# An LSTM over 128 steps: chunks of 4 steps instead of 8, the residual sum on VectorE, weights split in the matrix's own order

**Profile.** One profiled execution on the slowest core, in us unless ns is written; L12 is line 12 of the kernel. 1 busy time (PEld: TensorE's weight loads), 2 busy tenths in 40 slices (PEclk: granted clock), 3 DMA queues, 4 the chain that ended last, 5 costly groups with the idle time before them and its releaser, 6 DMA issues.

```text
span 767.2 us, 30130 instructions
## 1 busy us (share of the span) xinstructions
PE 708.6 (92%) x12712; PEld 332.4 (43%) x12712; DVE 511.8 (67%) x1681; ACT 314.3 (41%) x834; POOL 74.2 (10%) x154
## 2 busy tenths in 40 slices
PE   1798999999998999999998999989999899999996
PEld 0354444444443444444443444434444344444442
DVE  7986767676765767557765676757676576756654
ACT  2753444444442443443433434424444344444332
POOL 0000111110010101001010010101110011101101
PEclk9999999999999999999998999999999899999999
DMA  8901120202012020301202012120302102020100
GB/s 340 252 4 28 30 56 25 57 1 63 20 27 56 27 55 0 81 2 27 55 27 56 0 31 52 27 56 8 75 0 54 30 0 55 0 56 0 28 17 15
DMA packets 54259, 34.44 MB, mean 45 GB/s; under 512 B 3392, under 2 KB 53184, under 8 KB 53184
## 3 DMA queue, kind: packets, MB, share of 16 engines
q1 hardware_dynamic: 54208, 33.90, 17.2%
HBM read 25.49 MB, written 8.39 MB: 44 GB/s over the span
## 4 chain that ended last, share of the span: by engine, by line
PE 50%; issue 27%; DVE 17%; ACT 3%; POOL 2%; DMA 0%; POOLq 0%; SPq 0%; DVEq 0%
PE gates L651 27%; PE gates L644 22%; DVE h_part L530 3%; DVE h_part L518 2%; ACT if_act L349 2%; DVE h L526 2%; DVE hT L522 1%; PE gates L685 1%; DVE fc L502 1%; ACT tc L358 1%; DVE x_max L429 1%; DVE ig L504 1%; DVE c L508 1%; POOL out_buf L277 1%; DVE wx_max L413 1%
## 5 line engine op out<-in xcount | busy, mean ns | idle before, releaser
L651 PE MATMUL gates<-wh_part,hT 128*32 128x512 f16 x6144 | 368.4, 387 | 29.2 <-DVE hT L522 19.5
L644 PE MATMUL gates<-wx_part,x_part 128*32 128x512 f16 x6144 | 356.6, 382 | 21.7 <-ACT wx_part L315 19.6
L651 PEld LDWEIGHTS gates<-wh_part,hT 128*32 128x32 f16 x6144 | 153.8, 98 | 221.3 <-DVE hT L522 57.5
L644 PEld LDWEIGHTS gates<-wx_part,x_part 128*32 128x32 f16 x6144 | 166.0, 98 | 193.0 <-issue 26.9
L349 ACT ACTIVATE if_act<-gates,unscale 128x256 f32<-128x256 f32 x128 | 60.5, 473 | 373.9 <-PE gates L651 373.9
L502 DVE TENSOR_TENSOR fc<-if_act,c 128x128 f32<-128x128 f32 x128 | 37.4, 292 | 166.6 <-ACT if_act L349 153.2
L277 POOL TENSOR_TENSOR out_buf<-h,x_res 128x128 f32<-128x128 f32 x128 | 65.9, 518 | 550.0 <-DVE h L526 452.1
L518 DVE SCALAR_TENSOR_TENSOR h_part<-tc,h_scale,o_act 128x64 f16<-128x64 f32 x254 | 67.2, 264 | 30.8 <-ACT tc L358 30.8
L338 ACT ACTIVATE gates<-bias_units,seed_scale 128x512 f32<-128x512 f32 x120 | 80.7, 673 | 3.3 <-DVE seed_scale L410 3.3
L530 DVE SCALAR_TENSOR_TENSOR h_part<-h,h_scale,h_part 128x128 f16<-128x128 f32 x127 | 78.7, 619 | 4.5
L358 ACT ACTIVATE tc<-c 128x64 f32<-128x64 f32 x256 | 60.5, 308 | 51.2 <-DVE c L508 51.2
(11 more groups left out here) (62 smaller groups left out, 136.4 us busy)
## 6 DMA issues: line engine op xcount, KB each, us to landing
x_raw<-in_x_dram SPq DMA_DIRECT2D x64, 128.0 KB, 2.7
x_res<-in_x_dram SPq DMA_DIRECT2D x64, 128.0 KB, 3.1
out_dram<-out_buf SPq DMA_DIRECT2D x60, 128.0 KB, 2.5
wx_raw<-in_L_cond_Wx_dram SPq DMA_DIRECT2D x4, 1024.0 KB, 7.2
wh_raw<-in_L_cond_Wh_dram SPq DMA_DIRECT2D x4, 1024.0 KB, 11.8
out_dram<-out_buf SPq DMA_DIRECT2D x8, 64.0 KB, 1.8
bias_units<-in_L_cond_b_dram SPq DMA_DIRECT2D x4, 64.0 KB, 6.1
h_in<-in_cond_dram SPq DMA_DIRECT2D x4, 16.0 KB, 4.6
```

Source lines behind the costliest of these rows:

```text
L644: last = nc.tensor.matmul(gates[Q * j:Q * j + Q, s % PB, :], x_part[:, a, s % PB, m, :], wx_part[:, b, m, j, :], start=False, stop=False, ...
L651: last = nc.tensor.matmul(gates[Q * j:Q * j + Q, s % PB, :], hT[:, s % 2, a, m, :], wh_part[:, b, m, j, :], start=False, stop=stop, skip_g ...
```

**Old kernel.**

| | before |
|---|---|
| median of three runs (lowest to highest) | 768.39 us (765.55 to 768.52) |
| the profiled execution's own time | 769.05 us |
| its span | 767.2 us |
| granted TensorE clock, mean of the span | 0.981 |
| TensorE matmuls | 708.6 us busy (92%), 12712 |
| VectorE | 511.8 us busy (67%), 1681 |
| ScalarE | 314.3 us busy (41%), 834 |
| GpSimd | 74.2 us busy (10%), 154 |
| chain that ended last | PE 50%, issue 27%, DVE 17%, ACT 3%, POOL 2% |

**Computes.**

```python
def step(carry, xw_t):                 # xw = x @ Wx + b
    prev_h, prev_c = carry
    a = xw_t + prev_h @ Wh             # x (32, 128, 512), Wx and Wh (512, 2048), all f32
    i, f, o = (jax.nn.sigmoid(a[:, n * H:(n + 1) * H]) for n in range(3))
    g = jnp.tanh(a[:, 3 * H:])
    next_c = f * prev_c + i * g
    next_h = o * jnp.tanh(next_c)
    return (next_h, next_c), next_h
# h0 = cond_1024 (32, 512), c0 = 0; 128 steps in order
return x + h_of_all_steps
```

**Patch.** Chunks of x become 4 steps long, so the bodies of VectorE and ScalarE hold 8 steps and TensorE's holds 4; the x product runs three steps ahead instead of seven, in four PSUM banks, with a fifth for matmuls of zeros. The high and low parts of x are made in pieces of 2 steps instead of 4, the maximum and the transpose of a chunk in one operation each instead of two. GpSimd keeps only the reductions of maxima; VectorE adds h to x after the transposes of a step. The parts of the weights keep the order of the matrix and are cut into contiguous pieces; TensorE reads the columns of a block by a strided view. The first chunk gets its scale in a path of its own, the sums of magnitudes that bound the weights are shared differently between ScalarE and VectorE, and there are fewer matmuls of zeros while the first step waits for its weights.

```diff
-CH = 8
+CH = 4
 BODY = 2 * CH
-PB = 8
-PIECE = PB // 2
-PIECES = CH // PIECE
+PB = 4
 AHEAD = PB - 1
-HI_STEP = 10
-LO_STEP = 9
+PIECE = 2
 PARTS = 2
-WARM_START = 4
-WARM_END = 10
+WARM_START = 6
+WH_SHARE = 512
+WARM_END = 11
 HI, LO = 0, 1
-MID = 7
+MID = 10
+W_MID = 14
...
-        wx_part = sb("wx_part", [P, 2, M, J, GC], F16)
-        wh_part = sb("wh_part", [P, 2, M, J, GC], F16)
+        wx_part = sb("wx_part", [P, 2, M, G * H], F16)
+        wh_part = sb("wh_part", [P, 2, M, G * H], F16)
...
-        gates = ctx.enter_context(nc.psum_tensor("gates", [P, PB, GC], F32))
+        gates = ctx.enter_context(nc.psum_tensor("gates", [P, PB + 1, GC], F32))
...
+        def weight_pieces(m):
+            w = G * H // 2
+            return ((0, w // 2), (w // 2, w), (w, 2 * w)) if m == 0 else ((0, w), (w, 2 * w))
...
+        def unit_block(part, b, m, j):
+            return part[:, b, m, :].rearrange("p (g j c) -> p j g c", g=G, j=J)[:, j, :, :]
...
         def _(pool):
...
-            def residual(i, s):
-                k, r = s // CH, s % CH
-                if r == 0:
-                    pool.wait_ge(x_res_loaded[k % 2], 16 * J * (i + 1))
-                    pool.wait_ge(out_stored[k % 2], OUT_FREE + 16 * J * i)
-                pool.wait_ge(h_ready, step_of(i, s) + 1)
-                pool.tensor_tensor(
...
-                    op=ALU.add).then_inc(out_ready, 1)
-                if r == 1:
-                    x_top_of(i, k + 2)
...
+            with pool.Fori(1, NCH // 2 - 1) as i:
+                for k in (1, 2):
+                    x_top_of(i, k)
+            x_top_of(NCH // 2 - 1, 1)
...
         def _(act):
...
             def weight_hi(raw, part, scale, m, ready):
-                for j in range(J):
-                    act.activation(in_gates(part[:, HI, m, j, :]), unit_block(raw, m, j), ACT.Copy,
+                for a, b in weight_pieces(m):
+                    act.activation(part[:, HI, m, a:b], raw[:, m, a:b], ACT.Copy,
                                    scale=f32v(scale[:, :])).then_inc(ready, 1)
...
-                for d, q in due(HI_STEP, s, k):
-                    x_hi(i, k + d, q)
+                if r == 1:
+                    x_hi(i, k + 1, 1)
+                if r == 3:
+                    x_hi(i, k + 2, 0)
...
-            act.wait_ge(wx_in[M - 1], 16)
-            weight_sum(wx_raw, wh_part, M - 1, G * H // 2, G * H, wx_max[:, M:M + 1], wx_sums_ready)
+            act.wait_ge(wx_in[1], 16)
+            weight_sum(wx_raw, wh_part, 1, 0, G * H, wx_max[:, 1:2], wx_sums_ready)
+            first_hi()
+            for m, a in ((2, 0), (3, G * H // 2)):
+                act.wait_ge(wx_in[m], 16)
+                weight_sum(wx_raw, wh_part, m, a, G * H, wx_max[:, m:m + 1], wx_sums_ready)
...
-            with act.Fori(1, LAST) as i:
+            with act.Fori(1, LAST - 1) as i:
                 for s in range(BODY):
                     step(i, s)
-            for s in range(BODY):
-                step(LAST, s)
+            for n in (LAST - 1, LAST):
+                for s in range(BODY):
+                    step(n, s)
...
         def _(dve):
...
             def weight_lo(raw, part, scale, m, hi_ready, ready):
-                for j in range(J):
-                    dve.wait_ge(hi_ready, m * J + j + 1)
+                for n, (a, b) in enumerate(weight_pieces(m)):
+                    dve.wait_ge(hi_ready, pieces_before(m) + n + 1)
                     last = nc.vector.scalar_tensor_tensor(
-                        out=in_gates(part[:, LO, m, j, :]), in0=unit_block(raw, m, j),
-                        scalar=f32v(scale[:, :]), in1=in_gates(part[:, HI, m, j, :]),
-                        op0=ALU.mult, op1=ALU.subtract)
+                        out=part[:, LO, m, a:b], in0=raw[:, m, a:b], scalar=f32v(scale[:, :]),
+                        in1=part[:, HI, m, a:b], op0=ALU.mult, op1=ALU.subtract)
                 last.then_inc(ready, 1)
...
-                dve.wait_ge(out_ready, now + 1)
-                nc.vector.tensor_tensor(out=h[:, u, :], in0=tc[:, u, :], in1=o_act[:, u, :],
+                nc.vector.tensor_tensor(out=h[:, :], in0=tc[:, u, :], in1=o_act[:, u, :],
                                         op=ALU.mult).then_inc(h_ready, 1)
...
+                if r == 0:
+                    dve.wait_ge(x_res_loaded[k % 2], 16 * J * (i + 1))
+                    dve.wait_ge(out_stored[k % 2], OUT_FREE + 16 * J * i)
+                nc.vector.tensor_tensor(
+                    out=out_buf[:, k % 2, r, :].rearrange("p (x a) -> p x a", a=M),
+                    in0=h[:, :].rearrange("p (a x) -> p x a", a=M),
+                    in1=x_res[:, k % 2, r, :].rearrange("p (x a) -> p x a", a=M),
+                    op=ALU.add).then_inc(out_ready, 1)
...
-                for d, q in due(LO_STEP, s, k):
-                    x_lo(i, k + d, q)
-                if r < 2:
-                    x_max_half(i, k + 2, r)
+                if r == 0:
+                    x_lo(i, k + 1, 0)
+                    if known(i) and now == 0:
+                        x_turn_of(0, 2)
                 if r == 1:
                     step_scales(i, k + 1)
-                if r in (3, 4):
-                    x_turn_half(i, k + 2, r - 3)
-                if r == 4:
                     x_scales(i, k + 2)
+                if r == 2:
+                    x_lo(i, k + 1, 1)
+                    x_max_of(i, k + 3)
+                if r == 3:
+                    x_turn_of(i, k + 3)
...
-            with dve.Fori(1, LAST) as i:
+            with dve.Fori(1, LAST - 1) as i:
                 for s in range(BODY):
                     step(i, s)
-            for s in range(BODY):
-                step(LAST, s)
+            for n in (LAST - 1, LAST):
+                for s in range(BODY):
+                    step(n, s)
...
         def _(pe):
...
                     last = nc.tensor.matmul(
                         gates[Q * j:Q * j + Q, s % PB, :], hT[:, s % 2, a, m, :],
-                        wh_part[:, b, m, j, :], start=False, stop=stop, skip_group_check=True)
+                        unit_block(wh_part, b, m, j), start=False, stop=stop, skip_group_check=True)
...
                     last = h_product(0, a, b, m, stop=(m, b) == (M - 1, LO))
-                    if (m, b) != (M - 1, LO):
-                        warm_in(AHEAD, WARM_START)
+                    if (a, b) == (LO, HI) and m > 0:
+                        warm_in(WARM_START)
...
                 else:
-                    pe.wait_ge(o_ready, now)
-                    warm_in((s + AHEAD) % PB, WARM_END)
+                    warm_in(WARM_END)
                 recurrent(LOOPS, s + 1)
```

More of the change, by code:

```diff
@@ L91, in lstm_kernel @@
         x_floor = sb("x_floor", [P, 1], F32)
+        first_top = sb("first_top", [P, 1], F32)
         x_raw = sb("x_raw", [P, 2, CH, P], F32)
+        first_max = sb("first_max", [P, 1], F32)
+        first_exp = sb("first_exp", [P, 1], I32)
         x_max = sb("x_max", [P, 2], F32)
-        x_max1 = sb("x_max1", [P, 1], F32)
-        x_top = sb("x_top", [P, 1], F32)
+        x_top = sb("x_top", [P, 2], F32)
         x_exp = sb("x_exp", [P, 1], I32)
@@ L149, in lstm_kernel @@
         fixed = sem("fixed")
+        first_max_ready = sem("first_max_ready")
+        first_top_ready = sem("first_top_ready")
+        first_scale_ready = sem("first_scale_ready")
         x_max_ready = sem("x_max_ready")
@@ L183, in lstm_kernel, with pieces_before @@
         has_step = lambda i, s: not known(i) or step_of(i, s) < T
[L185 to L189, removed]
+        def weight_pieces(m):
+            w = G * H // 2
+            return ((0, w // 2), (w // 2, w), (w, 2 * w)) if m == 0 else ((0, w), (w, 2 * w))
+        def pieces_before(m):
+            return sum(len(weight_pieces(n)) for n in range(m))
+        def unit_block(part, b, m, j):
+            return part[:, b, m, :].rearrange("p (g j c) -> p j g c", g=G, j=J)[:, j, :, :]
         def of_units(t, f):
@@ L195, in of_blocks @@
             return t.rearrange("p (a x) -> p x a", a=M)[:, :, MW * f:MW * f + MW]
-        def due(step, s, k):
-            return [(d, q) for d in range(3) for q in range(PIECES)
-                    if CH * (k + d) + PIECE * q - step == s]
         block = ctx.enter_context(nc.Block())
@@ L236, in _ @@
                         sp.dma_start(h0_in[Q * j:Q * j + Q, :], h0_rows[j, :, :]).then_inc(h0_loaded, 16)
+                if m == 1:
+                    load_x(0, 1)
             for m in range(M):
                 sp.dma_start(wh_raw[:, m, :], wh_rows[m, :, :]).then_inc(wh_in[m], 16)
-                if m == 1:
-                    load_x(0, 1)
-                    for j in range(J):
-                        sp.dma_start(bias_units[Q * j:Q * j + Q, :].rearrange("p (g c) -> p g c", g=G),
-                                     bias_rows[j, :, :].partition_broadcast(Q)).then_inc(bias_loaded, 16)
+                if m == 0:
+                    sp.wait_ge(x_turned, 1)
```

(180 more changed lines are left out.)

49 lines of the change are left out of this document (19 added, 30 removed).

**Effect.** Change in run time: -6.3%.

The changed kernel takes 719.4 us (median, 718.83 to 720.11) against 768.25 us before (a fourth run moved the median from 768.39); the ratio is 0.937, 95% interval 0.935 to 0.940. The profiled execution has a span of 718.3 us at a mean granted TensorE clock of 0.992.

A forecast was written before the change was run, and what follows sets the result against it. The prediction took TensorE's 96 matmuls, 5.18 us a step, to bound the steady part. From 768 us it took 30 for loop returns, 6 for GpSimd's sum and 10 for the start: 722 us, between 711 and 770 in 8 of 10.

The forecast's parts named there:

- TensorE paces the steady part, so only its waits can be won: Steady steps: 96 matmuls, one every 2.59 us, make 5.18 us a step; gain only where TensorE waits.
- Free loop returns, minus 30: VectorE's 16-step loop: five returns cost about 30 us; the 8-step body's twelve returns likelier than not free.
- The sum on GpSimd, minus 6: VectorE waits 6.0 us for GpSimd's sum; on VectorE it takes some 0.3 us per step and fits: minus 6.
- The start, minus 10: Before the steady part: first gates perhaps 6 us earlier, slow steps after them lose some 4 us less.
- The other side, twelve returns at 6 us each and 794 us: VectorE's loop: each return still costs 6 us, 72 in place of 30; slower by over 0.5% given 0.17.

**Why the prediction was right, and which terms were off.**

The forecast was 722 us with a range of 711 to 770, and the kernel takes 719.4 us. The main cause of the 48.8 us is that TensorE no longer waits inside the steps: two changes to what VectorE and GpSimd do there account for 37.8 us. Taken apart from the kernel before (769.2 us when run again beside the experiments), in this order: placing VectorE's loop so that its return stalls no more gave 21.7 us (769.2 to 747.5 us, by 16 tiny memsets ahead of it and nothing else), moving the sum of h and x from GpSimd to VectorE as well gave 16.1 us (to 731.4 us), and the start and whatever else is left gave 12.0 us (to 719.4 us; 9.4 us between the two profiled spans).

**TensorE paces the steady part, so only its waits can be won: right.** A product starts every 2.59 us before and after. From the seventh step's gates to the last the changed kernel needs 627.65 us; the kernel before with loop and sum altered needs 627.03 us. Chunks of 4 steps, pieces of 2 and the strided reading of the weights change nothing there that can be seen.

**Free loop returns, minus 30: right in kind, too large in size.** The forecast held it likelier than not that the short body would return free. It did, but a short body was not needed: the place of the body in the program decides. With all 16 steps of the kernel before kept and the stream moved by 16 instructions, both idle spells of VectorE that nothing released (13.4 and 11.8 us) vanished. In the changed kernel a body of 16 steps took 730.0 us in one place and 720.8 us when moved by 16 instructions (one run each). The 8-step body was run in one place only; that it would return free in every place is not shown. The Trainium skill (Runtime: NRT & Kernel Launch, Instruction fetch mechanics) says that code is fetched in blocks of 256 instructions, two of them held, and that a branch to a target outside stalls. The runs agree: the instruction queue moved 36 packets where the loop stalled and 8 to 12 where it did not. The place of the second stall fits as well: it comes before the fourth compute instruction of the body in the kernel before, and before the fifth with 16 steps put back in the changed kernel, where, counted in the built programs, the body begins one instruction earlier. If the second stall marks a block's edge, then, as an estimate by the Trainium skill's figures, the body of 267 instructions reaches into three blocks before and into two when moved, and the new body of 159 instructions cannot reach into three.

The term came out at 21.7 us and not 30, for two reasons. The forecast priced five returns by one that it had read at 6 us, among the two dearest; by the starts of TensorE's products the five cost 5.1 to 6.2 us, about 28 in all. And TensorE's wait for the low f16 part of h grew from 8.7 to 14.8 us once the returns were free. Why it grew is not shown; GpSimd's idle time around its reductions grew with it, from 201.2 to 207.5 us.

**The sum on GpSimd, minus 6: right in kind, too small.** It gave 16.1 us. The forecast read the 6.0 us for which VectorE waited for GpSimd, not TensorE's own wait behind it, which was 8.7 us and, with the returns free, 14.8; moving the sum took all of it. So the two terms depend on each other: 30 and 6 make 36, and the two edits together gave 37.8 us. One term was 8 us too large and the other 10 too small, so that 722 lies this near to 719.4 is in part luck. The sum cost GpSimd's time twice, since behind a reduction it started after 7.3 us of idle time, and the reduction behind sums after 7.5. The Trainium skill (GPSIMD Engine Reference, 2.1 Instruction dispatch) says that the first call of a freshly loaded routine pays about 6 us of loading that no instruction shows. The trace agrees in kind, with 7.5 and 7.3 us at every change between the two operations in the loop and none where only reductions are left; that the idle time is loading is not shown. On VectorE the sum takes 338 ns a step, and it fits: the low part of h fell from 619 to 352 ns with GpSimd's sum gone.

**The start, minus 10: right, by the trace.** The seventh step's gates come at 84.67 us; in the kernel before with the loop moved and the sum on VectorE they come at 94.52 us. Of these 9.9 us the first gates give 4.8 and the next six steps 5.0; the forecast had 6 and 4. The forecast said that the splitting of the weights would bind in place of the first x products, and the trace shows it: TensorE stands idle 10.7 us until VectorE, behind the low parts of three of the four slices of a weight matrix (7.45 us), has rescaled the first bank. In the six steps, the old start made TensorE wait 2.4 us for the low part of an x piece and run the product behind it in 4.46 us in place of 2.76; the changed kernel does neither. Which edit of the start gave how much was not run apart.

**The other side, twelve returns at 6 us each and 794 us:** it did not come, since the 8-step body returned without a stall where it lies. Even in a bad place the price was lower in the changed kernel: five returns of a 16-step body cost 9.2 us, because TensorE waited 1.77 to 2.48 us in place of 3.35 to 3.54 and took 2.77 us for the product behind. Before, the granted clock in the five h products behind a gap was 0.50 to 0.62, where 0.50 is its lower level of 1.2 GHz, and each took 1.6 to 2.5 us more than at full speed.

**What to carry to other kernels.**

Idle time that "issue" ends at a fixed distance of steps points to the return of a loop; before shortening or unrolling the body, move it by a few instructions and count the packets of the instruction queue, as a return that costs 4 us may lie 16 instructions from one that costs nothing. Waits that hang on each other cannot be priced one by one from one trace: a wait that is small beside a stall can grow when the stall goes (here from 8.7 to 14.8 us), and it is safer to price both together. Where a gap recurs, read every one of its places: five returns that look alike cost 5.1 to 6.2 us. Alternating two kinds of operation on GpSimd within a loop can cost far more than the operations: here 201 us of GpSimd's idle time around 74 us of its work, which held TensorE up by 8.7 us, and by 14.8 us once the returns were free.

**What the runs showed of the hardware.**

- A return of VectorE's loop in the bad place brought two stalls, of 2.67 and 2.32 us in the kernel before and of 1.90 and 1.72 us in the changed kernel with 16 steps put back, three or four compute instructions apart. Five such returns made 25 packets more on the instruction queue (36 against 11).
- TensorE's loop returned without a visible gap with bodies of 8 steps (before) and of 4 (after), 96 matmuls and 96 weight loads a step.
- The operation that makes the low part of h, 128x128 with two inputs, took 0.71 us on VectorE while GpSimd's sum ran beside it (the median before) and 0.35 us without it.
- TensorE's granted clock fell to between 0.50 and 0.62 in the h products behind idle gaps of 3.35 to 3.54 us; in the two products read behind gaps of 2.33 and 2.48 us in the loop it was 1.00. Behind a gap of 2.40 us among the first steps it was 0.66, so the length of the gap alone does not settle it.
